# Weight chunks fetched eight ahead by a written schedule, in a two-layer attention and mixture-of-experts kernel

## Chip, cores and metric

The kernel runs on the 8 cores of one Trainium2 chip. Each core computes two of the 16 sequences and reads all weights itself. The time is the device time of the slowest core, in microseconds (us).

## What is computed

`x` is (16, 128, 256), the context `ctx_2048` too; all in float32. Four blocks are added to `x`, each on its layer norm:

```python
x = x + _L0_xattn_ref(_layernorm(x), ctx_2048, ctx_2048, gamma)   # 8 heads, head size 16, softmax over 256 channels
x = x + _L0_ffn_ref(_layernorm(x), ...)     # 16 experts, hidden 256, top 4, clipped gate * sigmoid, biases
x = x + _L1_xattn_ref(_layernorm(x), ctx_2048, ...)   # 16 heads in 8 groups, fp8 rounding of activations, q/k layer norm
x = x + _L1_ffn_ref(_layernorm(x), ...)     # causal attention (16 heads, 4 key heads, rotary), then 8 experts, hidden 512, top 2
...
gate_up = jnp.einsum('th,ehd->etd', x, gate_up_proj) + gate_up_proj_bias[:, None, :]
out = jnp.einsum('etd,edh->eth', (up + 1.0) * glu, down_proj) + down_proj_bias[:, None, :]
...
h = jax.nn.silu(xt @ w1[e]) * (xt @ w3[e])
out = out + w[:, e:e + 1] * (h @ w2[e])
```

## The kernel before, in words

**Weights.** They come in 60 chunks of 128 partitions by 1024 to 1536 columns: 0 to 15 are the experts of mixture b, 16 to 19 ("x") the projections of the context, 20 to 35 the cross attention c (two a group), 36 to 43 the causal attention d (two a group), 44 to 59 mixture e. A product of float32 quality is made of bf16 parts: an upper part (the weight rounded to bf16) and a lower part (what is left). A chunk takes three steps. `load` (L176): GpSimd issues a DMA that casts the float32 chunk into the upper buffer. `negate` (L184): ScalarE writes its negative into the lower buffer. `lower` (L195): GpSimd issues a second DMA that adds the float32 chunk to it. TensorE waits for the last. There are 16 slots of each part, and a ring of four semaphores for each kind of DMA: load n waits for the negation of chunk n-4, and from chunk 16 on until TensorE has used chunk n-16 (`used`); lower n waits for negation n and for lower n-4 to have landed. Negations are counted by one semaphore, `negated`.

**Order.** Each engine runs its own list, put together by `ticks`: in tick t every stage with lag L runs its step t-L, in the order of the list. Nothing is reordered afterwards, so an instruction that waits holds all that stand behind it. `fetch` is `lower(n)` and `load(n + 4)`. In the stages b, c, d and e, GpSimd's step u begins with the fetch of chunk FIRST + u + 4, and ScalarE's step u ends with, or holds, the negation of chunk FIRST + u + 5. In layer 0 the fetches come in the last steps only: the first load is in the fetch of step 8 of 16.

**Stages.** Layer 0's attention has 16 steps (2 sequences by 8 heads); TensorE does scores, transposition and weighted sum, ScalarE the exponentials and the copy of the transposed probabilities (L350), VectorE masks the query (L300), takes the minimum (L305) and the reciprocal (L312), and adds to `x` after every fourth head (L323), GpSimd scales the probabilities (L271). The update waits in step 3 for all small tables (`small_in`), which SyncE loads at the head. Mixture b has 16 steps, one an expert: 24 projecting products (L590), VectorE's clips, ScalarE's sigmoid (L543), GpSimd's product with it (L493), ScalarE's bf16 copy of h (L553, the first part), GpSimd's remainder (L498, the second part), 12 down products (L627) for which h's second part is needed. Its down products lag by 2 steps. Beside its end TensorE starts the context's projections (`ContextHeads`), ScalarE evacuates them (L804) with one negation behind each of the first four, and then makes the scaled tokens of c (L991). The cross attention c and the causal attention d have 16 and 8 steps; in d GpSimd's step is fetch, rotation of q, rotation of k (both L1181), and TensorE transposes q and k (L1252) when both are done; ScalarE's step u in d is copy of h-concat u-3, value u, evacuation of q and k u-1 (L1365, L1367), evacuation of probabilities u-2 (L1374), negation, exponentials u-1. Mixture e has 16 steps with a lag of 1: ScalarE's step is sigmoid (L545), first part (L553), negation; GpSimd's is fetch, second part (L498); VectorE multiplies (L738).

## Time and profile before

| what | value |
|---|---|
| time, median of 3 runs | 422.51 us (421.24 to 424.08) |
| profiled execution | 420.56 us; span of its slowest core (core 7) 418.8, of the cores 411.7 to 418.8 |
| busy | TensorE 359.1 us, ScalarE 273.6, VectorE 263.1, GpSimd 225.9 |
| DMA | 44.81 MB in 20952 packets, weights by the software queue: 43.00 MB |
| layer 0's attention / b / c / d / e | from 0 / 57 / 157 / 278 / 343 us |
| GpSimd after its first root | idle 3.41 us until 7.98, for ScalarE's upper half of the context |
| VectorE before a minimum in layer 0 | idle 1.33 to 1.41 us in most steps, for TensorE |

The profile is of one execution, on the slowest core. Each row of a timeline gives the start, the duration, the engine, the line and the operands, and in brackets how long the engine had been idle and what ended that. An instruction can start while the one before is still finishing, by some 0.1 us. [...]

### The profile page before, as it was taken

The page shows a single profiled execution, that of the slowest core. Times are in us where ns is not written, and L with a number is a line of the kernel's source. Part 1 is how long each engine was busy: PE and PEld are TensorE (multiplying, and loading weights), DVE is VectorE, ACT ScalarE, POOL GpSimd, SP SyncE. Part 2 cuts the span into 40 slices and gives each one's busy share as a digit, 9 for nine tenths or more (in the row PEclk, how much of TensorE's full clock was granted, in tenths as well). Part 3 has the DMA queues.
Part 4 walks back from the last instruction along what each step waited for, and adds up shares of the span by engine and source line. Part 5 has one row for each costly group of instructions (what it writes and reads, how often), then busy time and mean ns, then how long its engine had stood idle before and what let it go on. Part 6 is the DMA issues. An engine that isn't in the chain of part 4 may idle for free.

```text
span 418.8 us, 7974 instructions; the slowest of 8 cores (411.7 to 418.8 us)
## 1 busy us (share of the span) xinstructions
PE 359.1 (86%) x2720; PEld 277.3 (66%) x2720; DVE 263.1 (63%) x804; ACT 273.6 (65%) x626; POOL 225.9 (54%) x280
## 2 busy tenths in 40 slices
PE   7899789987799917688999997788999879998795
PEld 3566358776677405677888886536767558887683
DVE  5574246887888347779999999865647362232222
ACT  3667647877666585799999997227767526665431
POOL 4747727887697622476657664156354024664322
PEclk9999969999999976999999999999999989999997
DMA  3007999999999896868887874029988024999920
GB/s 86 13 3 101 143 155 157 154 161 153 158 157 159 110 147 96 117 82 120 123 104 108 125 106 72 1 31 149 134 119 130 19 24 73 156 156 159 151 40 26
DMA packets 20952, 44.81 MB, mean 107 GB/s; under 512 B 4384, under 2 KB 5424, under 8 KB 20912
## 3 DMA queue, kind: packets, MB, share of 16 engines
q0 software_dynamic: 17280, 43.00, 71.7%
q1 hardware_dynamic: 3632, 1.31, 1.4%
q8 instruction: 22, 0.36, 0.4%
q14 instruction: 18, 0.15, 0.1%
HBM read 87.03 MB, written 0.26 MB: 208 GB/s over the span
## 4 chain that ended last, share of the span: by engine, by line
PE 24%; DVE 21%; issue 17%; POOL 15%; DMA 14%; ACT 6%; SPq 0%; POOLq 0%; DVEq 0%; ACTq 0%
POOL ca_rstd L1173 5%; DMA w_lower<-in_e_w 4%; DVE ca_nq L1430 4%; PE ps L590 4%; DMA w_lower<-in_b_w 4%; DMA w_upper<-in_e_w 3%; DVE ca_stats L1404 3%; POOL w_lower L195 3%; PE ps L1239 3%; PE ps L1260 3%; PE ps L370 3%; DVE m_hid L724 2%; POOL m_hT L498 2%; DMA w_upper<-in_b_w 2%; PE ps L392 2%
## 5 line engine op out<-in xcount | busy, mean ns | idle before, releaser
L184 ACT ACTIVATE w_lower<-w_upper 128x1536 bf16<-128x1536 bf16 (+2 forms) x60 | 82.4, 1373 | 23.9 <-DMA w_upper<-in_b_w 9.9
L590 PE MATMUL ps<-m_XT,w_upper 128*128 128x256 bf16 x512 | 89.1, 280 | 10.3 <-DMA w_lower<-in_b_w 6.7
L590 PE MATMUL ps<-m_XT,w_lower 128*128 128x256 bf16 x256 | 71.4, 279 | 0.0
L590 PEld LDWEIGHTS ps<-m_XT,w_upper 128*128 128x128 bf16 x512 | 50.2, 100 | 21.1 <-DMA w_lower<-in_b_w 9.4
L498 POOL TENSOR_TENSOR m_hT<-m_hid,m_hT 128x512 bf16<-128x512 f32 x32 | 39.3, 1228 | 30.2 <-ACT m_hT L553 30.0
L627 PE MATMUL ps<-w_upper,m_hT 128*128 128x256 bf16 x256 | 44.3, 275 | 4.2 <-POOL m_hT L498 4.0
L738 DVE TENSOR_TENSOR m_hid<-ps,m_sig 128x512 f32<-128x512 f32 x16 | 11.1, 691 | 49.1 <-ACT m_sig L545 49.1
L1239 PE MATMUL ps<-w_upper,ct_xs 128*128 128x256 bf16 (+1 forms) x256 | 36.3, 258 | 2.3 <-DVE ct_xs L1018 2.3
L553 ACT ACTIVATE m_hT<-m_hid 128x512 bf16<-128x512 f32 x32 | 20.1, 629 | 24.0 <-DVE m_hid L738 12.2
L627 PE MATMUL ps<-w_lower,m_hT 128*128 128x256 bf16 x128 | 35.2, 275 | 0.0
L1153 POOL TENSOR_TENSOR ca_prob<-ca_prob,ca_rsum 128x512 f32<-128x512 f32 x16 | 16.8, 1050 | 32.9 <-DVE ca_rsum L1462 32.9
L1173 POOL TENSOR_TENSOR ca_rstd<-ca_var,half 128x6 f32<-128x6 f32 x16 | 22.0, 1376 | 21.2 <-DVE ca_var L1422 21.2
L724 DVE TENSOR_SCALAR m_hid<-m_hid 128x512 f32<-128x512 f32 x16 | 25.2, 1578 | 12.5 <-ACT m_hid L530 12.5
L627 PEld LDWEIGHTS ps<-w_upper,m_hT 128*128 128x128 bf16 x256 | 24.5, 98 | 9.8 <-POOL m_hT L498 7.0
L1239 PE MATMUL ps<-w_lower,ct_xs 128*128 128x256 bf16 (+1 forms) x128 | 29.8, 257 | 0.0
L1361 ACT ACTIVATE ca_qk<-ps,cs_hw 128x256 f32<-128x256 f32 (+1 forms) x64 | 27.8, 540 | 2.5 <-PE ps L1252 2.5
L590 PEld LDWEIGHTS ps<-m_XT,w_lower 128*128 128x128 bf16 x256 | 25.7, 100 | 3.5
L1239 PEld LDWEIGHTS ps<-w_upper,ct_xs 128*128 128x128 bf16 x256 | 23.8, 102 | 6.1 <-DVE ct_xs L1018 1.9
L493 POOL TENSOR_TENSOR m_sig<-m_gate,m_sig 128x512 f32<-128x512 f32 x16 | 22.5, 1409 | 7.8 <-ACT m_sig L543 7.8
L1350 ACT ACTIVATE ca_prob<-ps,ca_nmax 128x128 f32<-128x128 f32 x64 | 22.9, 380 | 5.6 <-DVE ca_nmax L1455 5.1
L1181 POOL TENSOR_TENSOR da_nq<-da_ra,da_rb 128x512 f32<-128x512 f32 (+1 forms) x16 | 13.9, 893 | 20.7 <-DVE da_rb L1446 20.7
L271 POOL TENSOR_TENSOR a_prob<-a_prob,a_rsum 128x512 f32<-128x512 f32 x16 | 17.2, 1076 | 11.5 <-DVE a_rsum L312 11.5
(233 smaller groups left out, 955.2 us busy)
## 6 DMA issues: line engine op xcount, KB each, us to landing
w_upper<-in_b_w POOLq DMA_DIRECT2D x16, 384.0 KB, 14.0
w_lower<-in_b_w POOLq DMA_DIRECT2D x16, 384.0 KB, 14.7
w_upper<-in_e_w POOLq DMA_DIRECT2D x16, 384.0 KB, 8.4
w_lower<-in_e_w POOLq DMA_DIRECT2D x16, 384.0 KB, 10.3
w_upper<-in_c_w POOLq DMA_DIRECT2D x16, 320.0 KB, 10.4
w_lower<-in_c_w POOLq DMA_DIRECT2D x16, 320.0 KB, 6.5
w_upper<-in_d_w POOLq DMA_DIRECT2D x4, 384.0 KB, 7.7
w_lower<-in_d_w POOLq DMA_DIRECT2D x4, 384.0 KB, 6.8
```

The costliest lines, as they stand in the source:

```text
L184: act.activation(self.parts[1][:, s, cols], self.parts[0][:, s, cols], ACT.Copy, scale=-1.0).then_inc(self.negated, 1)
L271: pool.tensor_tensor(prob[:, s], prob[:, s], rsum[:, s, :, None].to_broadcast([P, DC, D]), ALU.mult).then_inc(prob_ok, 1)
L493: pool.tensor_tensor(sig[:, s, :], gate[:, s, :], sig[:, s, :], ALU.mult).then_inc(glu_ok, 1)
L498: pool.tensor_tensor(hT[:, s, 1].rearrange("p f t -> p (f t)"), hid[:, s, :], hT[:, s, 0].rearrange("p f t -> p (f t)"), ALU.subtract).the ...
L553: act.activation(hT[:, s, 0].rearrange("p f t -> p (f t)"), hid[:, s, :], ACT.Copy).then_inc(h_hi, 1)
L590: mm = pe.matmul(GU[:, 2 * (u % 2) + half, blocks(f)], w.part(a, FIRST + u, at, at + P), XT[:, b, ch, :], start=(ch == 0 and (a, b) == PRO ...
L627: mm = pe.matmul(OUT[:, e % 2 * B + t, 0:D], hT[:, u % 2, b, f, t * P:(t + 1) * P], w.part(a, FIRST + u, at, at + D), start=(part == 0 and ...
L724: dve.tensor_scalar(hid[:, s, :], hid[:, s, :], 7.0, -7.0, ALU.min, ALU.max).then_inc(clip_ok, 1)
L1173: pool.tensor_tensor(rstd[:, p, :], var[:, p, :], k.half[:, 0:NH], ALU.pow).then_inc(rstd_ok, 1)
L1239: mm = pe.matmul(QKV[:, bank, lo * P:hi * P], tokens(which, xpart, ch, b), weights, start=(ch == 0 and (wpart, xpart) == PRODUCTS[0]), sto ...
L1350: ins = act.activation(prob[:, p, h, :], S[:, h * P:(h + 1) * P], ACT.Exp, bias=nmax[:, p, h:h + 1], scale=-1.0, accum_out=sums[:, p, h:h ...
L1361: ins = act.activation(qk[:, p, a:b, :].rearrange("p h d -> p (h d)"), TQ[:, a // 4, a % 4 * P:(a % 4 + b - a) * P], ACT.Identity, bias=hw ...
```

## The change

The constant `AHEAD = 4` gives way to `BEFORE = 8`. Loads of chunks 0 to 3 are issued on GpSimd at the head, behind the first root; fetches 0 to 7 (lower n, load n + 4) come in every second step of layer 0. VectorE negates chunks 0 to 7 in those steps and chunk 8 after its last update; ScalarE negates none in layer 0 and from chunk 9 on, where it first waits for VectorE's nine. In b and x everything is shifted by four chunks. In c, d and e three tables (`LOADS`, `LOWERS`, `NEGATES`) say which chunks are loaded, completed and negated in which step; -1 stands for the normalization ahead of the stage. Ring, slots, sizes and the number of transfers are unchanged.

```diff
--- before.py
+++ after.py
@@ -140,8 +140,24 @@
     RING = 4
-    AHEAD = 4
     LEAD = 4
+    BEFORE = 8
+    LOADS = {
+        "c": {**{u: [32 + u] for u in range(4)}, **{u: [27 + u] for u in range(9, 16)}},
+        "d": {-1: [43, 44], 0: [45, 46], 1: [47], 2: [48, 49], 3: [50], 4: [51], 5: [52], 6: [53], 7: [54]},
+        "e": {-1: [55, 56], 0: [57], 1: [58], 2: [59]},
+    }
+    LOWERS = {
+        "c": {**{u: [28 + u] for u in range(8)}, 13: [36], 14: [37], 15: [38]},
+        "d": {-1: [39, 40], 0: [41, 42], 1: [43], 2: [44, 45], 3: [46], 4: [47], 5: [48], 6: [49], 7: [50]},
+        "e": {-1: [51, 52], **{u: [53 + u] for u in range(7)}},
+    }
+    NEGATES = {
+        "c": {**{u: [29 + u] for u in range(7)}, 11: [36], 12: [37], 13: [38], 14: [39], 15: [40]},
+        "d": {0: [41, 42], 1: [43, 44], 2: [45], 3: [46, 47], 4: [48], 5: [49], 6: [50], 7: [51]},
+        "e": {-1: [52], **{u: [53 + u] for u in range(7)}},
+    }
     def __init__(self, k):
...
@@ -166,8 +182,6 @@
     def load(self, pool, n):
-        if not 0 <= n < len(self.chunks):
-            return
         r, (s, cols) = n % self.RING, self.cols(n)
...
@@ -175,19 +189,23 @@
         pool.dma_start(self.parts[0][:, s, cols], self.chunks[n]).then_inc(self.upper_in[r], 16)
+    def negate_on_vector(self, dve, n):
+        s, cols = self.cols(n)
+        dve.wait_ge(self.upper_in[n % self.RING], 16 * (n // self.RING + 1))
+        dve.tensor_scalar(self.parts[1][:, s, cols], self.parts[0][:, s, cols], -1.0, None,
+                          ALU.mult).then_inc(self.negated, 1)
     def negate(self, act, n):
-        if not 0 <= n < len(self.chunks):
-            return
         s, cols = self.cols(n)
+        if n == self.BEFORE + 1:
+            act.wait_ge(self.negated, n)
         act.wait_ge(self.upper_in[n % self.RING], 16 * (n // self.RING + 1))
...
     def lower(self, pool, n):
-        if not 0 <= n < len(self.chunks):
-            return
         r, (s, cols) = n % self.RING, self.cols(n)
...
@@ -197,6 +215,17 @@
         self.load(pool, n + self.LEAD)
+    def planned(self, pool, tag, u):
+        for n in self.LOWERS[tag].get(u, ()):
+            self.lower(pool, n)
+        for n in self.LOADS[tag].get(u, ()):
+            self.load(pool, n)
+    def negate_planned(self, act, tag, u):
+        for n in self.NEGATES[tag].get(u, ()):
+            self.negate(act, n)
     def part(self, which, n, lo, hi):
...
@@ -255,6 +284,8 @@
         root(0)
+        for n in range(w.LEAD):
+            w.load(pool, n)
         pool.wait_ge(k.ctx_hi, 1)
...
@@ -272,7 +303,8 @@
         def fetch(u):
-            w.fetch(pool, u - (STEPS - w.AHEAD))
+            if u % 2 == 0:
+                w.fetch(pool, u // 2)
         later = lambda u: root(u) if u else None
...
@@ -326,7 +358,13 @@
                 k.cross.make(dve)
-        ticks(STEPS, [(-1, measure), (-1, query), (0, minimum), (1, reciprocal), (1, cross_scales), (5, update)])
+        def negate(u):
+            if u % 2 == 0:
+                w.negate_on_vector(dve, u // 2)
+        ticks(STEPS, [(-1, measure), (-1, query), (0, minimum), (1, reciprocal), (1, cross_scales), (3, negate),
+                      (5, update)])
+        w.negate_on_vector(dve, w.BEFORE)
     @block.scalar
...
@@ -349,9 +387,7 @@
                            ACT.Copy).then_inc(evac_ok, 1)
-        def negate(u):
-            w.negate(act, u - (STEPS - w.AHEAD - 1))
-        ticks(STEPS, [(1, exps), (3, evacuate), (3, negate)])
+        ticks(STEPS, [(1, exps), (3, evacuate)])
     @block.tensor
...
@@ -479,6 +515,7 @@
             pool.memset(mv[:], 0.0).then_inc(consts, 1)
+            w.planned(pool, tag, -1)
         for g in range(B):
...
@@ -499,12 +536,17 @@
         def fetch(u):
-            w.fetch(pool, FIRST + u + w.AHEAD)
+            if m.clipped:
+                w.fetch(pool, w.BEFORE + u)
+            else:
+                w.planned(pool, tag, u)
         ticks(STEPS, [(0, fetch), (1, second_part), (0, glu)] if m.clipped else [(0, fetch), (0, second_part)])
...
         act.wait_ge(k.small_in, k.SMALL)
+        if rms:
+            w.negate_planned(act, tag, -1)
         act.wait_ge(turned, 1)
...
@@ -552,7 +594,10 @@
         def negate(u):
-            w.negate(act, FIRST + u + w.AHEAD + 1)
+            if m.clipped:
+                w.negate(act, w.BEFORE + u + 1)
+            else:
+                w.negate_planned(act, tag, u)
         ticks(STEPS, [(1, first_part), (0, gates), (0, up), (0, negate)] if m.clipped
...
@@ -822,7 +867,7 @@
                 if f < self.CHUNKS:
-                    w.negate(act, FIRST + f + w.AHEAD + 1)
+                    w.negate(act, FIRST + f + w.BEFORE + 1)
     def after_norm(self):
@@ -832,14 +877,14 @@
     def fetch(self, pool, i):
-        self.w.fetch(pool, self.FIRST + i + self.w.AHEAD)
+        self.w.fetch(pool, self.FIRST + i + self.w.BEFORE)
...
-def double_norm(k: Kernel, tag, first, second, scope, src_ok, heads=None):
+def double_norm(k: Kernel, w: Weights, tag, first, second, scope, src_ok, heads=None):
@@ -861,6 +906,8 @@
             heads.fetch(pool, 0)
+        else:
+            w.planned(pool, tag, -1)
         for j in range(1 if first is None else 2):
...
@@ -978,7 +1025,7 @@
         heads.after_moe()
-        TP, turned, _ = double_norm(k, "c", None, buf.norm, scope, src_ok, heads)
+        TP, turned, _ = double_norm(k, w, "c", None, buf.norm, scope, src_ok, heads)
         heads.after_norm()
...
@@ -1039,7 +1086,7 @@
         fin_ok, hi_ok, self.lo_ok = k.sems("dt", "fin_ok hi_ok lo_ok")
-        TP, turned, first_norm = double_norm(k, "d", *norms, scope, src_ok)
+        TP, turned, first_norm = double_norm(k, w, "d", *norms, scope, src_ok)
         cols = lambda g: slice(g * P, (g + 1) * P)
...
@@ -1182,7 +1229,7 @@
         def fetch(u):
-            w.fetch(pool, FIRST + u + w.AHEAD)
+            w.planned(pool, tag, u)
         if cross:
...
@@ -1374,7 +1421,7 @@
         def negate(u):
-            w.negate(act, FIRST + u + w.AHEAD + 1)
+            w.negate_planned(act, tag, u)
         def concat(u):
...
```

## Rows read from the trace of the kernel before

**Rows 1.** Busy time of the engines in mixture b and cross attention.
```profile
57.20:131.30 74.10, 65.87 (x555) 54.55 (x554) 58.33 (x100) 50.42 (x79) 55.66 (x59) 0.96 1.06 157
...
169.50:253.60 84.10, 76.45 (x703) 68.52 (x700) 77.23 (x359) 78.62 (x222) 53.59 (x56) 1.00 0.80 112
```

**Rows 2.** Timeline of ScalarE at layer 0's end and b's start.
```profile
47.06 1.48 ACT L184 ACTIVATE w_lower<-w_upper 128x1536 bf16<-128x1536 bf16 x1 [0.69 <-DMA w_upper<-in_b_w]
...
48.45 0.58 ACT L350 ACTIVATE a_probT<-ps 128x512 f32<-128x512 f32 x1
...
53.13 1.49 ACT L184 ACTIVATE w_lower<-w_upper 128x1536 bf16<-128x1536 bf16 x1 [4.10 <-DMA w_upper<-in_b_w]
```

**Rows 3.** Timeline of ScalarE, mixture b and the tokens of the cross attention.
```profile
71.45 0.63 ACT L553 ACTIVATE m_hT<-m_hid 128x512 bf16<-128x512 f32 x1 [1.40 <-DVE m_hid L730]
...
97.59 0.63 ACT L553 ACTIVATE m_hT<-m_hid 128x512 bf16<-128x512 f32 x1 [1.02 <-DVE m_hid L730]
...
135.42 0.63 ACT L553 ACTIVATE m_hT<-m_hid 128x512 bf16<-128x512 f32 x1 [0.84 <-DVE m_hid L730]
...
150.17 3.75 ACT L991 ACTIVATE m_gate<-ps,cs_norm 128x256 bf16<-128x256 f32 x8
```

**Rows 4.** Timeline of GpSimd after b, and DMA issues of 160 to 200 us.
```profile
137.83 0.82 POOL L176 DMA_DIRECT2D w_upper<-in_c_w  x1
...
w_upper<-in_c_w POOLq DMA_DIRECT2D x6, 320.0 KB, 7.2
```

**Rows 5.** Groups of VectorE by form, 128x1024 bf16.
```profile
L920 DVE TENSOR_SCALAR m_gate<-m_gate 128x1024 bf16<-128x1024 bf16 x2 | 0.8, 422 | 9.5 <-ACT m_gate L991 9.5
```

**Rows 6.** Timelines of ScalarE, GpSimd and TensorE in the causal attention.
```profile
280.33 1.05 ACT L184 ACTIVATE w_lower<-w_upper 128x1024 bf16<-128x1024 bf16 x1
...
284.36 1.49 ACT L184 ACTIVATE w_lower<-w_upper 128x1536 bf16<-128x1536 bf16 x1
...
280.95 1.68 POOL L1181 TENSOR_TENSOR da_nq<-da_ra,da_rb 128x512 f32<-128x512 f32 x2 [2.06 <-DVE da_rb L1446]
...
282.96 0.71 PE L1252 MATMUL ps<-ident,da_nq 128*128 128x128 f32 x5
...
287.85 0.71 PE L1252 MATMUL ps<-ident,da_nq 128*128 128x128 f32 x5
...
293.96 0.71 PE L1252 MATMUL ps<-ident,da_nq 128*128 128x128 f32 x5
```

**Rows 7.** Waits, and timelines of ScalarE and GpSimd, in the mixture e.
```profile
PEld ps L590 <- DMA w_lower<-in_e_w: 4.5, 4, 1.7
...
370.70 0.60 ACT L545 ACTIVATE m_sig<-ps 128x512 f32<-128x512 f32 x1 [0.57 <-PE ps L590]
...
372.59 1.47 ACT L184 ACTIVATE w_lower<-w_upper 128x1536 bf16<-128x1536 bf16 x1
...
374.63 0.60 ACT L545 ACTIVATE m_sig<-ps 128x512 f32<-128x512 f32 x1 [0.57 <-PE ps L590]
...
374.35 0.89 POOL L195 DMA_DIRECT2D w_lower<-in_e_w  x1 [0.40 <-ACT w_lower L184]
...
374.95 0.84 POOL L176 DMA_DIRECT2D w_upper<-in_e_w  x1
...
376.69 1.15 POOL L498 TENSOR_TENSOR m_hT<-m_hid,m_hT 128x512 bf16<-128x512 f32 x1 [0.90 <-ACT m_hT L553]
```

**Rows 8.** Timeline of TensorE at the end of the kernel.
```profile
413.41 0.39 PE L627 MATMUL ps<-w_upper,m_hT 128*128 128x256 bf16 x2 [2.00 <-POOL m_hT L498]
...
414.09 0.63 PE L627 MATMUL ps<-w_upper,m_hT 128*128 128x256 bf16 x2
```

**Rows 9.** Timeline of VectorE in layer 0, and the page's DMA queues.
```profile
23.74 0.46 DVE L323 SCALAR_TENSOR_TENSOR x<-ps,s_gamma,x 64x256 f32<-64x256 f32 x1
...
q0 software_dynamic: 17280, 43.00, 71.7%
...
q1 hardware_dynamic: 3632, 1.31, 1.4%
```

## The prediction, made before the result was known

> **What bounds the kernel now.** I read the busy time of the engines by stage first [rows 1], then who waits for the weights, then the chain through the few places where weights and computation meet. The reader is to see that the DMA engines are full over the whole first mixture of experts (share 1.06 at 157 GB/s), while in the cross attention VectorE is busy 77.2 of 84.1 us, with a DMA share of 0.80. So the weights can set the pace in the first and not in the second. Three places pay for weights today. At the end of layer 0's attention ScalarE waits for an upper chunk before it negates it: once 0.69 us ahead of the last step's copy, once 4.10 us ahead of the transposed tokens [rows 2]. In the mixture b, ScalarE's first-part copies come 4.36 us apart from 71.45 to 97.59 (26.14/6) and 4.73 apart from there to 135.42 (37.83/8) [rows 3]: the engines' own pace, then the DMA's. After it, ScalarE negates four chunks between its evacuations, and the activations of the cross tokens (L991) start only at 150.17, 14.75 us after the last copy [rows 3, 4]. In the last mixture TensorE waits 4.5 us for lower chunks, in 4 waits [rows 7].
>
> **The head, layer 0's attention.** Four loads now stand behind the first root on GpSimd, which sits idle there waiting for ScalarE's half of the context, so their issue is covered. From then on one lower and one load follow every second step: 768 KB per pair, about 5.0 us at 157 GB/s [rows 1]. The weights so start some 27 us earlier than the first load of today. The negations of chunks 0 to 7 go from ScalarE to VectorE. A bf16 tensor_scalar of 128x1024 takes 422 ns [rows 5], a chunk of 1536 thus about 0.6 us (an estimate by columns); it lies after the reciprocal, where VectorE waits for TensorE in most steps (1.3 to 1.4 us in the table above). ScalarE's negations, 1.48 us each, leave; of them the last steps pay. Without the one at 47.06, and its wait of 0.69, the last copy can start about 2.1 us earlier, and two stretched steps give 0.5 back. Against it stands the ninth negation, which VectorE runs after its last update and before the statistics of b: +0.6, on the path. At b's start the negation at 53.13 (1.49 us) stood before the transposed tokens; 1.1 to 1.4 of it goes [rows 2]. Sum: -2.6 + 0.6 - 1.2 = -3.2. I add +0.5 for the context load, which now shares the engines with weights; nothing in the trace shows that mix, so its bounds are 0 and 1.5, and I stay near zero because that load is issued before the weights are.
>
> **Mixture b.** Lower n+8 still waits only for the negation of the step before, so GpSimd's order is as it was. With eight chunks in hand the DMA's pace is not met: 5.0 us a chunk against 4.36, over 16 steps, is 10 us of 27 gained. What goes is the stretch, 8 x (4.73 - 4.36) = -3.0 [rows 3]. Next late is the loop through GpSimd, ScalarE and VectorE.
>
> **Between b and c.** The fourth negation there is of chunk 28, whose load is issued where chunk 24's is today, 2.4 us after the last copy (137.83 against 135.42). The backlog is gone by then, so it lands in about the 7.2 us of the steady stage [rows 3, 4], and with the negation (1.2) and the evacuation (0.6) ScalarE reaches L991 at 2.4 + 7.2 + 1.8 = 11.4 us instead of 14.75: -3.3. Bounds: -5 (landing in 5.5) and 0 (a backlog as today). Cross attention itself gives nothing: VectorE holds it [rows 1]. The four issues that move ahead of d's root fall into a long wait of GpSimd for VectorE: nothing.
>
> **The causal attention d.** Here the schedule adds a wait. Negations 41 and 42 are in ScalarE's step 0, and lowers 41 and 42 in GpSimd's step 0, ahead of the two rotations of that step; today a lower waits for the negation of the step before. The same holds for chunks 43 (step 1), 45 (step 2) and 46 (step 3). Behind the waiting GpSimd stand the rotations, and for them waits TensorE's transposition of q and k (L1252). Step 0: ScalarE starts 41 at 280.33 (1.05 us), then 42 (1.49) until 282.8; GpSimd sees it 0.3 later, issues lower 42 and two loads (0.6 each), and rotates for 1.68: the transposition starts at 286.6, not at 282.96: +3.6 [rows 6]. Step 1: from the transposition to the start of the negation 1.40, then 1.05 + 0.3 + 1.2 of issues + 1.7 = 5.7, against the 4.89 of today between 282.96 and 287.85: +0.9. Step 2: about 2.0 until the negation (a second evacuation goes first), 1.49 + 0.3 + 1.8 + 1.7 = 7.3 against 6.11: +1.2. Step 3: +0.1. Sum +5.8, bounds 4 and 7.5.
>
> **The last mixture e.** ScalarE's negation of chunk 53+u and GpSimd's lower of the same chunk are both in step u, and the lower stands ahead of the second part of h, for which the down products wait. Today the second part follows ScalarE's copy at once. Now it comes after the negation (1.47), the 0.29 until the lower, and 0.6 for the issue: 374.95, where it would start some 0.15 after the negation's start of 372.59; +2.2 a step; with a load in steps 0 to 2, +2.8 [rows 7]. Today the second part is ready 3.4 us after the end of the step's projections (374.63 is its sigmoid, 0.2 after; 377.84 its end) and TensorE comes to it after 3.93 (the sigmoids' distance), so 0.5 is to spare. The step after a delayed one rides free, since its projections were pushed back too: steps 0, 2, 4 and 6 pay, with 2.8, 6.2 - 3.93 = 2.3, and 5.6 - 3.93 = 1.7 twice: +8.5. The waits for lower chunks, 4.5 us, go. Net +4.0. Two lowers and two loads ahead of e's root end about when its variance is ready: +0.2. If ScalarE or GpSimd were the engines that had the time, this would cost nothing; they have the time, but not in this order.
>
> **The clock.** TensorE was granted half its clock right after an idle stretch of 2.0 us at the end: two matmuls take 0.63 us at 414.09 and 0.39 at 413.41 [rows 8]. The new waits leave it idle 3.6 us once in d, and 2.8 and 2.3 us in e. Each fall costs between 0 and 2.6 us: the 24 of a step's 36 products that are projections take 3.93 x 24/36 = 2.6 at full speed, and twice that at half. I take 1.5 in all, bounds 0 and 6, nearer the low end because b ran at a mean clock of 0.96 in spite of its own waits [rows 1].
>
> **The sum** on the profiled execution (420.56 us, span 418.8): -3.2 + 0.5 - 3.0 - 3.3 + 5.8 + 4.0 + 0.2 + 1.5 = +2.5, 423.1. That execution lay 1.95 below the median of 422.51, so the median to come is 425.0.
>
> **Rivals.** (1) The order of lower and negation in d and e costs little, because a delayed step is caught up: then only the gains stand, -9.0, plus the 4.5 of e, hence 409 to 415 for what the gains carry. For it: all four stalls are real waits for weights. Against it: TensorE has only 0.5 us to spare in e, and d's delays are sums of instructions that stand behind each other. 0.16. (2) The small tables. GpSimd's loads now start while SyncE is still issuing some sixteen small tables, and VectorE's update at 23.74 is the first to need all of them [rows 9]. A weight packet takes 0.28 us (71.7% of 16 engines over 418.8 us, 17280 packets). If every small packet waits for one weight packet, some 2300 of the 3632, 144 an engine, need 40 us: the tables come at 46, the attention stands for 22 us: 447. It decides from the point where they land after 24 us. [...] No row here shows two loaded queues side by side, so I give the stall 0.08. (3) The clock falls at most of the new gaps, in d and e: +4 more, 429. 0.20. (4) DMA stays behind and the lead is used up, as b's demand is what it was: the waits stay in b, -3 only of the gains, 432. Against it: 27 us of head start. 0.06.
>
> **How the numbers follow.** Forecast 425 with 0.50, its own range 420 to 430. The range for 8 in 10 reaches to rival 3 and into rival 1: 414 to 432. About 1% (4.2 us) is what a measurement of this kernel can tell. Faster by over 1% (under 418.3) is rival 1 and the low tail of the forecast: 0.20. Slower by over 1% (over 426.7): rivals 2 to 4 (0.34) less what of rival 3 stays under, and a tail of the forecast: 0.36. Within: 0.44.
>
> **What would show it.** Right: no ScalarE wait for an upper chunk before 130 us; copies 4.3 to 4.4 us apart all through b; L991 some 10 us earlier; GpSimd waiting for ScalarE's L184 ahead of its rotations in d's first four steps, the transpositions about 3.6, 0.9 and 1.2 us later; GpSimd's second part 2.2 us after ScalarE's copy in e's first seven steps, and waits of TensorE for GpSimd in every second. Wrong: an update of layer 0 that starts well after 24 us; a DMA share under 0.9 in b with waits left; transpositions of d on today's distances.

## The result: slower, 444.2 us against 422.1

The changed kernel takes 444.23 us (median of 4 runs, 443.25 to 453.84), the kernel before 422.1 us on the same chip (421.24 to 424.08). The ratio is 1.0515, 95% interval 1.0469 to 1.0562. The forecast of 425.0 and its range of 414 to 432 missed it. In the execution of 453.84 us the cores of one die were granted a mean clock of 0.861 to 0.915 (the others 0.942 to 0.953), and the kernel before had such an execution too (443.98 us, its median there 421.7); the ratios are taken without them. The second rival, the small tables, is what happened at the head, and behind it the order in d and e and the clock cost more than their terms.

The page of the changed kernel, first its span and TensorE's and the DMA's slices, then the two data queues (packets, MB, share of 16 engines):

```profile
span 442.8 us, 7975 instructions; the slowest of 8 cores (424.4 to 442.8 us)
...
PE   6853989999998937789999987858999786788995
...
DMA  6992899799999897675234662579999266785000
...
q0 software_dynamic: 17280, 43.00, 68.5%
q1 hardware_dynamic: 3632, 1.31, 1.7%
```

TensorE's third and fourth slices (22 to 44 us) hold a hole that layer 0 had not had; the DMA engines are full in it and then empty.

I compared the two executions by landmarks of the program: the update of layer 0, the first and the last of b's copies, the cross tokens, the transpositions of c and d, the sigmoids of e. Each line is the time between two landmarks, so that a delay is counted once:

| from, to | before | after | change | predicted |
|---|---|---|---|---|
| start, first copy of b | 66.53 | 79.46 | +12.9 | -2.7 |
| first to last copy of b | 68.89 | 64.85 | -4.0 | -3.0 |
| last copy, cross tokens | 14.75 | 12.24 | -2.5 | -3.3 |
| cross tokens, last transposition of c | 105.41 | 105.07 | -0.3 | 0 |
| to the first transposition of d | 27.38 | 32.24 | +4.9 | +3.6 |
| d, first to last transposition | 40.88 | 45.79 | +4.9 | +2.2 |
| to the first sigmoid of e | 23.65 | 23.89 | +0.2 | +0.2 |
| e, first to last sigmoid | 62.66 | 71.38 | +8.7 | +4.0 |
| last sigmoid, end | 8.65 | 7.88 | -0.8 | 0 |
| the clock, all stages | | in the lines above | | +1.5 |
| sum | 418.8 | 442.8 | +24.0 | +2.5 |

Two of the landmarks of the kernel before, the last update of layer 0 and the first copy of b:

```profile
50.17 0.49 DVE L323 SCALAR_TENSOR_TENSOR x<-ps,s_gamma,x 64x256 f32<-64x256 f32 x1 [5.58 <-PE ps L392]
...
66.53 0.63 ACT L553 ACTIVATE m_hT<-m_hid 128x512 bf16<-128x512 f32 x1 [0.29 <-DVE m_hid L730]
```

**The head.** VectorE's timeline around the first update, and the landing of the table it waited for (issues: KB, then us from issue to landing; SyncE issued it at 17.46):

```profile
25.44 0.15 DVE L344 RECIPROCAL a_rsum<-a_sums 128x2 f32<-128x2 f32 x1
40.10 0.48 DVE L355 SCALAR_TENSOR_TENSOR x<-ps,s_gamma,x 64x256 f32<-64x256 f32 x1 [14.51 <-DMA s_b_db<-in_b_db]
```

```profile
s_e_chan<-in_e_chan SPq DMA_DIRECT2D x1, 2.0 KB, 12.3
s_b_db<-in_b_db SPq DMA_DIRECT2D x1, 16.0 KB, 22.5
```

The update answers to the one at 23.74 [rows 9]. In the kernel before that last table was issued at 11.57 and took 3.0 us; so 5.9 us of the delay lie in SyncE's own issues, which come later beside the weights, and 19.5 in the landing. All engines stand behind VectorE, and the clock falls from 1.00 to 0.50 (windows: busy us and number of instructions of TensorE, its weight load, VectorE, ScalarE, GpSimd; granted clock as a share of full speed; busy share of the DMA engines; GB/s written):

```profile
25.00:30.00 5.00, 2.97 (x15) 1.54 (x13) 0.59 (x2) 1.77 (x6) 2.52 (x5) 1.00 1.07 155
30.00:35.00 5.00, 0.00 (x0) 0.00 (x0) 0.00 (x0) 0.00 (x0) 0.00 (x0) 0.63 0.99 149
35.00:40.00 5.00, 0.00 (x0) 0.00 (x0) 0.00 (x0) 0.00 (x0) 0.00 (x0) 0.50 0.15 26
40.00:45.00 5.00, 4.05 (x11) 2.60 (x12) 4.75 (x17) 2.11 (x8) 2.19 (x3) 0.51 0.02 5
```

On the other cores the first update came between 26.5 and 39.7 us. The two where VectorE did not stand for the table, cores 2 and 6, have spans of 431.1 and 424.4, the two shortest.

**Mixture b and the cross tokens.** ScalarE, answering to [rows 3]:

```profile
79.46 0.63 ACT L595 ACTIVATE m_hT<-m_hid 128x512 bf16<-128x512 f32 x1 [0.29 <-DVE m_hid L775]
...
144.31 0.63 ACT L595 ACTIVATE m_hT<-m_hid 128x512 bf16<-128x512 f32 x1 [0.85 <-DVE m_hid L775]
...
154.90 1.27 ACT L204 ACTIVATE w_lower<-w_upper 128x1280 bf16<-128x1280 bf16 x1 [4.30 <-DMA w_upper<-in_c_w]
...
156.55 3.76 ACT L1038 ACTIVATE m_gate<-ps,cs_norm 128x256 bf16<-128x256 f32 x8
```

The copies are 4.32 us apart from end to end (64.85 / 15): the engines' own pace. One wait for an upper chunk is left, the fourth negation's before the cross tokens.

**The causal attention d.** ScalarE, GpSimd and TensorE in its first step, answering to [rows 6]:

```profile
287.33 2.42 ACT L204 ACTIVATE w_lower<-w_upper 128x1024 bf16<-128x1024 bf16 x2
...
288.69 0.91 POOL L213 DMA_DIRECT2D w_lower<-in_d_wo  x1 [4.54 <-ACT w_lower L204]
290.06 0.85 POOL L213 DMA_DIRECT2D w_lower<-in_d_w  x1 [0.46 <-ACT w_lower L204]
290.62 1.40 POOL L190 DMA_DIRECT2D w_upper<-in_e_w  x2
291.71 2.00 POOL L1228 TENSOR_TENSOR da_nq<-da_ra,da_rb 128x512 f32<-128x512 f32 x2
...
293.86 1.10 PE L1299 MATMUL ps<-ident,da_nq 128*128 128x128 f32 x5 [3.73 <-POOL da_nq L1228]
...
301.62 0.71 PE L1299 MATMUL ps<-ident,da_nq 128*128 128x128 f32 x5
...
309.06 0.74 PE L1299 MATMUL ps<-ident,da_nq 128*128 128x128 f32 x5 [1.47 <-POOL da_nq L1228]
```

The chain is there as written: two negations, two lowers, two loads, two rotations, and only then the transposition. The five products take 1.10 us where they took 0.71: the granted clock was 0.51 from 294 to 298 and 0.64 from 298 to 302.

**The last mixture e.** ScalarE, GpSimd and TensorE, then TensorE's window behind the gap, answering to [rows 7]:

```profile
366.88 0.58 ACT L587 ACTIVATE m_sig<-ps 128x512 f32<-128x512 f32 x1
...
377.06 0.60 ACT L587 ACTIVATE m_sig<-ps 128x512 f32<-128x512 f32 x1 [6.84 <-PE ps L635]
...
367.28 0.92 POOL L213 DMA_DIRECT2D w_lower<-in_e_w  x1 [10.88 <-ACT w_lower L204]
367.88 0.88 POOL L190 DMA_DIRECT2D w_upper<-in_e_w  x1
368.44 1.50 POOL L535 TENSOR_TENSOR m_hT<-m_hid,m_hT 128x512 bf16<-128x512 f32 x1
...
370.00 0.61 PE L672 MATMUL ps<-w_upper,m_hT 128*128 128x256 bf16 x2 [3.87 <-POOL m_hT L535]
...
370.00:374.00 4.00, 4.00 (x19) 2.87 (x20) 0.00 (x0) 0.22 (x1) 2.56 (x3) 0.50 0.95 147
```

TensorE did 19 entries of work in 4 us, where a full window at clock 1.00, 386 to 390 us, has 39. The distances of the sigmoids are 3.34, 10.18, 3.93, 6.57, 3.93, 6.00, 3.93, 5.99 and then 3.93: every second one pays up to the eighth, and the four that paid for the DMA before (5.12, 4.92, 5.22, 4.54) are gone. The waits of the page say it in one line each (total, times, longest):

```profile
POOL w_lower L213 <- ACT w_lower L204: 66.3, 28, 12.6
...
PEld ps L672 <- POOL m_hT L535: 22.5, 21, 4.2
```

### The profile page after: what moved, and what is told of

The parts are those of the page before. It is cut to its first block, busy times and chain, and to the rows that moved or that the text cites. A ratio compares the mean times of both kernels' runs of the same rounds, so it can differ in the third digit from the quotient of the medians.

```text
span 442.8 us, 7975 instructions; the slowest of 8 cores (424.4 to 442.8 us)
## 1 busy us (share of the span) xinstructions
PE 366.8 (83%) x2720; PEld 281.8 (64%) x2720; DVE 270.0 (61%) x813; ACT 262.2 (59%) x617; POOL 228.7 (52%) x280
## 4 chain that ended last, share of the span: by engine, by line
DVE 21%; PE 20%; POOL 20%; issue 19%; ACT 8%; DMA 7%; SPq 4%; POOLq 0%; DVEq 0%; ACTq 0%
PE ps L635 6%; DMA s_b_db<-in_b_db 5%; POOL w_lower L213 4%; POOL ca_rstd L1220 4%; DVE ca_nq L1477 4%; POOL m_hT L535 3%; PE ps L672 3%; DVE ca_stats L1451 3%; SPq L89 3%; DVE m_hid L769 3%; POOL w_upper L190 3%; POOL m_sig L530 2%; PE ps L1344 2%; PE ps L1307 2%; DVE ca_y L1516 2%
## 5 line engine op out<-in xcount | busy, mean ns | idle before, releaser
L635 PE MATMUL ps<-m_XT,w_upper 128*128 128x256 bf16 x512 | 91.1, 283 | 0.2 <-DVE m_XT L724 0.2
L635 PE MATMUL ps<-m_XT,w_lower 128*128 128x256 bf16 x256 | 72.4, 283 | 0.0
L204 ACT ACTIVATE w_lower<-w_upper 128x1536 bf16<-128x1536 bf16 (+2 forms) x51 | 68.8, 1356 | 4.4 <-DMA w_upper<-in_c_w 4.3
L635 PEld LDWEIGHTS ps<-m_XT,w_upper 128*128 128x128 bf16 x512 | 52.0, 102 | 8.5 <-DVE m_XT L724 0.7
L535 POOL TENSOR_TENSOR m_hT<-m_hid,m_hT 128x512 bf16<-128x512 f32 x32 | 40.7, 1271 | 27.1 <-ACT m_hT L595 27.0
L213 POOL DMA_DIRECT2D w_lower<-in_e_w x16 | 15.3, 959 | 50.9 <-ACT w_lower L204 50.9
L672 PEld LDWEIGHTS ps<-w_upper,m_hT 128*128 128x128 bf16 x256 | 23.6, 99 | 25.3 <-POOL m_hT L535 22.5
L1220 POOL TENSOR_TENSOR ca_rstd<-ca_var,half 128x6 f32<-128x6 f32 x16 | 21.7, 1359 | 22.4 <-DVE ca_var L1469 22.4
L406 PE MATMUL ps<-ctxn,a_qm 128*128 128x256 f32 x64 | 18.6, 418 | 15.4 <-DVE a_qm L332 15.4
L1286 PE MATMUL ps<-w_lower,ct_xs 128*128 128x256 bf16 (+1 forms) x128 | 29.8, 257 | 0.0
L587 ACT ACTIVATE m_sig<-ps 128x512 f32<-128x512 f32 x16 | 9.5, 596 | 34.1 <-PE ps L635 34.1
L769 DVE TENSOR_SCALAR m_hid<-m_hid 128x512 f32<-128x512 f32 x16 | 21.6, 1348 | 12.1 <-ACT m_hid L572 12.1
L302 POOL TENSOR_TENSOR a_prob<-a_prob,a_rsum 128x512 f32<-128x512 f32 x16 | 19.8, 1251 | 17.3 <-DVE a_rsum L344 17.3
```

What stands on the lines that cost most here:

```text
L204: act.activation(self.parts[1][:, s, cols], self.parts[0][:, s, cols], ACT.Copy, scale=-1.0).then_inc(self.negated, 1)
L213: pool.dma_start(self.parts[1][:, s, cols], self.chunks[n], accum_op=ALU.add).then_inc(self.lower_in[r], 16)
L302: pool.tensor_tensor(prob[:, s], prob[:, s], rsum[:, s, :, None].to_broadcast([P, DC, D]), ALU.mult).then_inc(prob_ok, 1)
L406: mm = pe.matmul(S[:, u % SLOTS, c * D:(c + 1) * D], qm[:, u % SLOTS, c * P:(c + 1) * P], ctxn[:, b, :], start=True, stop=True)
L535: pool.tensor_tensor(hT[:, s, 1].rearrange("p f t -> p (f t)"), hid[:, s, :], hT[:, s, 0].rearrange("p f t -> p (f t)"), ALU.subtract).the ...
L635: mm = pe.matmul(GU[:, 2 * (u % 2) + half, blocks(f)], w.part(a, FIRST + u, at, at + P), XT[:, b, ch, :], start=(ch == 0 and (a, b) == PRO ...
```

## The experiments

The kernel before took 421.7 us (median) on the chip of the first four runs and 418.1 on that of the next three, so kernels of different batches are compared by their ratio to the kernel before, which ran beside each. The changed kernel stands at 1.0515.

### The tables first

```diff
-        for n in range(w.LEAD):
-            w.load(pool, n)
...
         def fetch(u):
-            if u % 2 == 0:
-                w.fetch(pool, u // 2)
+            if u == 0:
+                pool.wait_ge(k.small_in, k.SMALL)
+                for n in range(w.LEAD):
+                    w.load(pool, n)
+            if u in w.EARLY:                      # (4, 5, 7, 8, 10, 11, 13, 14)
+                w.fetch(pool, w.EARLY.index(u))
```

VectorE's `negate` follows the same tuple.

> The changed kernel, but the first four loads wait for all small tables (in GpSimd's tick 4 of layer 0, where they had landed at about 14.6 us in the kernel before); the eight fetches and VectorE's negations follow in later steps. Theory A (the stall at the first update is made by the weights that run beside the tables): the update of layer 0 is back at about 24 us, the stall of 14.5 us and the half clock behind it are gone, nothing else changes: 444 - 15.5 = 428 to 430, and b still runs at 4.3 us a step. Rival B (the stall belongs to VectorE's negations, or to loads as such, not to the tables): the update stays late, 440 or more. Rival C (the head start is too short now, the lead is used up): the update is in time but ScalarE or VectorE waits for upper chunks at layer 0's end, 433 to 438.

Measured: 438.56 us, ratio 1.0392 (1.0339 to 1.0445). The last table lands 2.4 us after its issue and the first update is at 24.92: the stall was made by the weights. But only 1.2% came back, since rival C holds too. VectorE at the end of layer 0:

```profile
50.99 0.56 DVE L196 TENSOR_SCALAR w_lower<-w_upper 128x1536 bf16<-128x1536 bf16 x1 [4.12 <-DMA w_upper<-in_b_w]
...
55.90 0.56 DVE L196 TENSOR_SCALAR w_lower<-w_upper 128x1536 bf16<-128x1536 bf16 x1 [3.83 <-DMA w_upper<-in_b_w]
```

With loads from 14.6 us on the lead is short, and chunks 7 and 8 are waited for. The first copy of b is at 71.06, between the 66.53 of before and the 79.46 of after; the cross tokens come 15.0 us after the last copy.

### Issues behind the computation

```diff
-            ticks(STEPS, [(0, fetch), (0, rotate(0)), (0, rotate(1))])
+            ticks(STEPS, [(0, rotate(0)), (0, rotate(1)), (0, fetch)])
...
-        ticks(..., if m.clipped else [(0, fetch), (0, second_part)])
+        ticks(..., if m.clipped else [(0, second_part), (0, fetch)])
```

> The changed kernel, but GpSimd issues its DMAs of a step behind its computation: in d behind both rotations, in e behind the second part of h. The three tables are as in the changed kernel. Theory A (lowers that wait for a negation of their own step hold the rotations and the second part): d's first transposition comes 4.9 us earlier, its next steps 4.9 in sum, and e's stretched steps (6.0, 2.6, 2.1, 2.1) go: -9.8 and -13, while e's waits for lower chunks stay away: 444 - 22 = 421 to 423. Rival B (the delay only moves: a lower issued later lands later, and TensorE waits for the weights instead): 432 or more, with waits of the weight load for w_lower in d or e. Rival C (only part is due to the order; the clock, or ScalarE's own order, holds the rest): 427 to 431.

Measured: 427.56 us, ratio 1.0145 (1.0095 to 1.0195). In e theory A holds to the number: from first to last sigmoid 58.58 us instead of 71.38, which is also 4.08 under the kernel before. In d the first two distances are back at 4.89 and 6.11, and the third is 13.79 instead of 6.62. ScalarE waits there:

```profile
301.02 1.48 ACT L204 ACTIVATE w_lower<-w_upper 128x1536 bf16<-128x1536 bf16 x1 [4.64 <-DMA w_upper<-in_e_w]
```

It is chunk 45, loaded in step 0 (now at 289.54, behind the rotations) and negated in step 2. The transposition that follows comes 13.79 us after the one before:

```profile
299.73 0.71 PE L1299 MATMUL ps<-ident,da_nq 128*128 128x128 f32 x5
...
313.52 0.71 PE L1299 MATMUL ps<-ident,da_nq 128*128 128x128 f32 x5
```

The written schedule left no room for the later load; the 7.2 us are the main part of why this run missed its 421 to 423. The first transposition of d gave back 3.7 of its 4.9 (28.51 us from the last one of c, against 32.24 and 27.38). The time lies in rival C's range, but what is left comes from a new wait and not from the parts that C names.

### Both, and with a semaphore for gamma

> Both edits of the two runs before in one kernel. Theory A (two separate faults of an otherwise gaining change): the two add up, 444 - 15.5 - 22 = 406 to 408, ratio to the kernel before 0.962 to 0.967. Rival B (with both stalls gone the DMA engines become the bound, since a stall gave them time to catch up): waits for upper or lower chunks come back in b or e, 411 to 418. Rival C: no better than the kernel before, 420 or more.

Measured: 422.77 us, ratio 1.0013 (0.9982 to 1.0043), no measurable difference from the kernel before. The two repairs add up (1.2% and 3.7% against 5.0%), but each brought its own new wait: 20.1 us from the last update to b's first copy (16.4 before), 13.66 in d. By its time this is rival C, though the gains are there: the new waits eat them.

```diff
-                dve.wait_ge(k.small_in, k.SMALL)
+                dve.wait_ge(k.gamma_in, 16)
...
         def cross_scales(u):
-            if u == STEPS // 2:
+            if u == STEPS - 1:
                 k.cross.make(dve)
```

The weights start at the head again, and the issues stay behind the computation.

> Issues behind the computation as in the second run; the weights start at the head as in the changed kernel, but the update of layer 0 waits for gamma alone (its own semaphore), and the scales of the cross attention, the next user of the tables, are made in the last step of layer 0 (about 48 us) instead of after step 8. Theory A (a small packet waits for one weight packet, so the tables come at 26 to 40 us whatever else runs): nobody waits for them, 405 to 407, a little below the third run because the weights start 10 us earlier. Rival B (the last table lands only when the weight queue runs empty, which in the changed kernel the stall itself brought about): the queue never runs empty now, VectorE stands at the scales or at b's start until it does, 412 or more, up to 430.

Measured: 416.82 us, ratio 0.9842 (0.9778 to 0.9906). The first update is at 25.36, but the stall has only moved to the next user of the tables:

```profile
51.21 0.20 DVE L998 RECIPROCAL cs_inv<-s_c_in_scale 128x8 f32<-128x8 f32 x1 [7.59 <-DMA s_b_db<-in_b_db]
```

```profile
48.00:50.00 2.00, 1.84 (x9) 0.81 (x9) 0.00 (x0) 0.00 (x0) 0.00 (x0) 1.00 1.09 161
50.00:52.00 2.00, 0.45 (x3) 0.00 (x0) 0.79 (x9) 0.00 (x0) 0.00 (x0) 1.00 0.99 135
```

The table took 29.8 us. The DMA engines were full when it landed, so it did not need an empty queue, as rival B said in its strict form; nor did it come at 26 to 40 us whatever else ran, as theory A said. Over the cores of this run it took 5.5 to 29.8 us.

The traces show what it waited for. These are the packets of the two queues, q0 with the weights and q1 with SyncE's loads (packets, MB, share of 16 engines), in the changed kernel from 8 to 18 us and in this run from 31 to 51:

```profile
q0 software_dynamic: 525, 1.46, 98.5%
q1 hardware_dynamic: 567, 0.05, 7.9%
...
q0 software_dynamic: 1122, 3.06, 104.2%
q1 hardware_dynamic: 58, 0.01, 0.6%
```

In the first stretch, with most of the tables under way, there is about one small packet for each packet of the weights' queue (567 against 525). In the last 20 us it is 58 small packets, where the weights' queue has 70 an engine (1122 / 16). The trace has start, length and size of every packet. The 58 begin with the last of c_hw and come in the order in which SyncE issued the tables, in runs of eight of one size with one of 4 bytes behind: 16 bytes (d_chan), twice 512 (d_cos, d_sin), 64, 32, 16 (the tables of e), and last one of 1024 (b_db). Of the gaps between their starts 51 are over 0.1 us, and 42 of these 0.23 to 0.38 us long; in 48 of the 51 a weight packet of 3072 bytes fills the gap, its start within 0.02 us of the small packet's end and its end within 0.02 us of the next one's start. With the weight packets shifted in time by up to 3 us, the same test finds 8 of 51 on average and 13 at most. Eight packets are a sixteenth of a table of 128 rows, so this looks like one engine of the 16; the trace does not name the engines, and that part is inferred. So the packets show the first half of theory A, one weight packet behind each small one, and by the inference the last table is late because it stands last in such a line.

### Another last table

```diff
-            for n in names[1:]:
+            for n in [names[1], names[-1], *names[2:-1]]:
```

> The changed kernel, but SyncE issues the table that landed last (the down biases of b, 16 rows of 1 KB) directly behind gamma. In the changed kernel it landed at 39.96 us on the profiled core and at 26 to 39 on the others, the table before it (e_chan) at 29.2 on the profiled core, up to 22 us after its issue on others. Theory A (a few rows in few engines' queues suffer most; the order of the tables matters): on the slowest core the update starts by about 30 us instead of 40, and 4 to 9 us come back, 435 to 440. Rival B (whatever is last in SyncE's queue is starved by the weights): the last of the remaining tables lands as late as before, no change, 442 to 446.

Measured: 441.85 us, ratio 1.0546 (1.0502 to 1.0589), the changed kernel's within the intervals. Rival B: now e_chan is last, and the update waits for it on all eight cores (first updates at 31.0 to 38.7). It is not the only late one: the table issued before it took 16.6 to 22.4 us on six of the cores. That fits the packets of the fourth run, where the tables came in the order of their issue: the last one stands behind all the others, whichever it is.

```profile
37.99 0.47 DVE L355 SCALAR_TENSOR_TENSOR x<-ps,s_gamma,x 64x256 f32<-64x256 f32 x1 [13.01 <-DMA s_e_chan<-in_e_chan]
```

### The order alone, in the kernel before

> The kernel before, with GpSimd's DMA issues behind its computation in d and e, as in the second run. Theory A (the order of issue and computation matters only where a lower waits for a negation of its own step; before, it waits for one of the step before): within 0.5% of the kernel before, the waits for lower chunks in e (4.5 us) stay. Rival B (GpSimd's issues ahead of its computation cost time in themselves, so that part of what the second run gained has nothing to do with the change): faster by 1% or more, 418 or less. Rival C (lowers issued later land later, the waits in e grow): slower by 1%.

Measured: 423.13 us, ratio 1.0102 (1.0062 to 1.0142): rival C. e takes 66.76 us instead of 62.66, and the waits for chunks there grow, those of TensorE's weight load for lower chunks from 4.5 to 8.9 us, and those of ScalarE for upper chunks from 5.7 to 12.0:

```profile
ACT w_lower L184 <- DMA w_upper<-in_e_w: 12.0, 7, 2.0
```

In d it changes nothing (40.87 us). So the order by itself gains nothing; in these runs it gains where a lower waits for a negation of its own step, and only with chunks in hand.

### All repairs

```diff
-        "d": {-1: [43, 44], 0: [45, 46], 1: [47], 2: [48, 49], 3: [50], ...     # LOADS
+        "d": {-1: [43, 44], 0: [45, 46], 1: [47], 2: [48], 3: [49, 50], ...
-        "d": {-1: [39, 40], 0: [41, 42], 1: [43], 2: [44, 45], 3: [46], ...     # LOWERS
+        "d": {-1: [39, 40], 0: [41, 42], 1: [43], 2: [44], 3: [45, 46], ...
-        "d": {0: [41, 42], 1: [43, 44], 2: [45], 3: [46, 47], ..., 7: [51]},    # NEGATES
+        "d": {0: [41, 42], 1: [43], 2: [44], 3: [45, 46], ..., 7: [50, 51]},
```

> The fourth run (own semaphore for gamma, issues behind the computation), with the down biases of b issued behind gamma and with the pairs of d's tables spread: load, lower and negate one chunk a step where the changed kernel has a pair in steps 1 and 2, so that three steps lie between the load of a chunk and its negation. Theory A (the 7.1 us that the fourth run still loses in d's step 2 to 3, 13.2 instead of 6.6, come from chunk 45, which is negated two steps after a load that the new order issued later): d runs on 4.9, 6.1 and 6.6 us again, 416.8 - 6.6 = 410, and another 2 to 4 if no table is waited for in layer 0: 406 to 410, ratio 0.963 to 0.972. Rival B (the DMA engines are the bound in d, whatever the order): a wait of 3 us or more for an upper chunk comes back in another step, 413 to 417.

Measured: 409.75 us, ratio 0.9774 (0.9735 to 0.9812). d runs at 4.89, 6.10 and 6.62 again, 40.87 us in all: theory A for the schedule. The wait for the tables stayed (8.1 us for e_chan, at 52.06), which fits the part of the ratio that is missing (theory A had 0.963 to 0.972).

### Waiting for the tables in groups

```diff
+        own = {"gamma": self.gamma_in, **{n: self.b_in for n in ("b_db", "b_rw", "b_rb", "b_chan", "b_bias")}}
...
-                sp.dma_start(...).then_inc(self.small_in, 16)
+                sp.dma_start(...).then_inc(own.get(n, self.small_in), 16)
...
+        @block.vector                    # between b and c
+        def _(dve):
+            k.cross.make(dve)
```

> The seventh run, but the small tables are waited for in groups: gamma alone by the update of layer 0, the five tables of b (issued next) by b, and all others by c, d and e; the scales of the cross attention are made between b and c, where VectorE waits for ScalarE anyway. In the seventh run VectorE stood 8.1 us before those scales, for a table that landed at about 52 us, and the last update of layer 0 came at 53.75 us instead of 50.17. Theory A (the tables cost only through who waits for them; the mix with the weights costs nothing itself): last update at 50 to 51, first copy of b at 66 to 67, everything behind as in the seventh run: 3 to 3.5 us less, 406 to 407, ratio 0.968 to 0.972. Rival B (the wait was hidden: with it gone VectorE waits for upper chunks 7 and 8, as in the first run): no change, 409 to 410, ratio 0.976 to 0.979.

Measured: 407.82 us, ratio 0.9735 (0.9706 to 0.9765), the best of all and the only one with neither fault. The expectation was a little too good: 0.968 to 0.972. No wait for a table is left, and the first copy of b is at 64.30, 2.2 before the kernel before's. The step from the run before (0.4% by the ratios, whose intervals overlap) is not sure by the times; the spans of the two profiled executions are 410.0 and 406.4.

```profile
50.04 0.49 DVE L357 SCALAR_TENSOR_TENSOR x<-ps,s_gamma,x 64x256 f32<-64x256 f32 x1 [4.36 <-PE ps L426]
```

### Work in the gap

```diff
+            if rms and u == 0:
+                k.keep_clock(pe, 12)
             pe.wait_ge(h_lo, u + 1)
```

> The changed kernel, but TensorE runs 12 products on constant data (about 0.28 us each, 3.3 us) in the gap ahead of the first down product of e, where it stood 3.87 us. They end before the second part is ready, so by themselves they cost nothing. Theory A (of the 6.0 us that the second distance of e's sigmoids grew, 10.18 against 4.16, about 3.1 are the wait and the rest is the half clock granted right after it): the distance falls to 7.0 to 7.5 us and the granted clock stays at 1.00. Rival B (the wait alone makes it, the products behind it being pushed back twice): it stays at 9.5 to 10.2.

One profiled execution of the changed kernel with the filler. ScalarE and TensorE, and TensorE's window around the gap:

```profile
363.42 0.58 ACT L587 ACTIVATE m_sig<-ps 128x512 f32<-128x512 f32 x1
370.69 0.60 ACT L587 ACTIVATE m_sig<-ps 128x512 f32<-128x512 f32 x1 [3.93 <-PE ps L635]
...
362.51 2.75 PE L102 MATMUL ps<-still 128*128 128x512 bf16 x12
366.55 0.39 PE L674 MATMUL ps<-w_upper,m_hT 128*128 128x256 bf16 x2 [1.28 <-POOL m_hT L535]
...
360.00:376.00 16.00, 13.46 (x109) 10.22 (x106) 2.70 (x5) 8.28 (x10) 6.93 (x9) 1.00 0.66 93
```

Theory A: the distance is 7.27 instead of 10.18, the granted clock 1.00 from 360 to 376. It is 7.25 to 7.27 on all eight cores, where the changed kernel had 8.54 to 10.18. So of the 6.0 us that this step grew, 3.1 are the wait and 2.9 the clock; on the other cores the clock took 1.3 to 2.9 in this step. Where it took less, the next paying step took more: on the five cores with 8.54 to 8.66 the fourth distance is 8.2 instead of 6.57, where the wait alone makes 6.40 (six cores of this run). So the half clock of the first two gaps of e cost about 3 us on seven of the eight cores, and 1.8 on the eighth. The later distance that had no filler is 6.4 us on six cores and 8.07 on two, with the clock at 0.75 behind it on the profiled one: whether a gap of some 2.3 us lets the clock fall was not the same on all.

## Why the prediction was wrong, point by point

- **The head** ("that load is issued before the weights are", +0.5, and the tables left to rival 2 at 0.08). This is the step that failed most: +12.9 for -2.7. The prediction had the mechanism, one weight packet for every small packet, the place and nearly the size (tables at 46, stall 22; measured 40 and 14.5), and gave it little weight because no row showed two loaded queues side by side. Measured here, the last table took 22.5 us beside the weights and 3.0 without them; 567 small packets ran beside 525 of the weights, and in the fourth run one weight packet filled 48 of the 51 gaps between small ones. A mechanism with a full working and no row against it deserved more than 0.08.
- **The gain of the head itself** (-3.2 + 0.5) came out near the mark, -2.2 in the kernel that waits for its tables in groups, but by luck, since it is made up otherwise than the prediction wrote. The context load lost 1.6 us there (8.88 against 7.28) and the first update 2.3. Both came back by the last update (50.04 against 50.17), where the prediction had 2.6 less, and the way from there to b's first copy gained 2.1, where it had +0.6 - 1.2.
- **Mixture b** (-3.0): right, -4.0. No wait for weights, the pace is the engines'. **b to c** (-3.3): right in kind, -2.5; the load of chunk 28 was issued 2.4 us after the last copy as written, and took 8.2 us to land instead of 7.2.
- **d** (+5.8): the chain was right and its size was not, +9.8. The transposition of step 0 came 3.9 us later counted from the first value copy (287.16 to 293.86 against 280.16 to 282.96); another 1.0 lies before it, where TensorE's last products of c ran at 0.42 us each instead of 0.27, at a granted clock of 0.50 (277.3 to 279.0 us) instead of 1.00 (271.2 to 272.6 before). TensorE had stood 1.65 us before them in both kernels; why the clock fell in one of them only is open. Step 1 cost 2.9 for 0.9, since TensorE itself was late with its projections at a clock of 0.51 to 0.64; step 2 1.3 for 1.2; step 3 0.9 for 0.1.
- **e** (+8.5 - 4.5): the pattern was right (steps 0, 2, 4, 6 pay, the others ride free, the DMA's waits go: -4.1). The four paid 6.0, 2.6, 2.1 and 2.1 for 2.8, 2.3, 1.7 and 1.7. The three small excesses of 0.35 would fit if TensorE had some 0.15 us to spare and not 0.5, but 0.17 of the first is the clock (6.57 against 6.40), and no run shows the rest. The large one is mostly the clock's 2.9.
- **The clock** (+1.5 in all): in the first gap of e alone it cost 2.9 on the profiled core, at the end of c 1.0, and in d's step 1 about 2. The last is an estimate, from 2.9 measured less the 0.9 of the chain. The fall that the prediction read at the end of the kernel before was to 0.51 (414.0 to 418.8 us), and the falls in d and e were as deep (0.51 and 0.50). Drawing the size from b's mean of 0.96, a stage without gaps of 4 us, was the error; one fall in e cost even more than the bound of 2.6 that the prediction gives.

## What to carry to other kernels

Before bulk transfers are moved ahead, list every small transfer issued in the same stretch, count its rows, and see who waits for all of them on one semaphore; wait for what is needed, in the order in which it is needed. In a list that runs in order, an issue that waits for another engine's work of the same step stands behind the computation of that step, and the chunks must then be loaded a step earlier. In this kernel a gap of 4 us of TensorE was to be priced at the gap plus about three us of half clock (3.1 to 3.2 on seven cores, 1.8 on one), part of it behind the next gap, and twelve products in the gap took 1.3 to 2.9 us of that away in its step.

## What the runs showed of the hardware that I had not expected

- Small loads of SyncE's queue took turns with the weight packets, about one small packet for one weight packet (567 against 525; 48 of 51 gaps filled by one weight packet in the fourth run). A table took 1.7 to 4.3 us in the kernel before, over all cores. Beside the weights those in the middle mostly took 8 to 13 us on the profiled core and up to 23.0 on others, and the last one, of 16 KB, 8.0 to 22.5 over the cores and 29.8 at most in the fourth run. Between 18 and 20 us of the changed kernel, with only 57 weight packets, 991 small ones ran. SyncE's issues stretched too, from 0.43 us each to 3.72 at most in the changed kernel, over all cores.
- A bf16 negation of 128x1536 on VectorE takes 0.54 us alone, and took 2.25 while GpSimd worked on two-operand products, the first of them already running. The one at 23.34, with such a product beginning 0.15 us after it, took 0.53. Why it did is not shown, since no run takes GpSimd's products away:

```profile
16.71 1.34 POOL L302 TENSOR_TENSOR a_prob<-a_prob,a_rsum 128x512 f32<-128x512 f32 x1
17.86 1.32 POOL L302 TENSOR_TENSOR a_prob<-a_prob,a_rsum 128x512 f32<-128x512 f32 x1
17.36 2.25 DVE L195 TENSOR_SCALAR w_lower<-w_upper 128x1536 bf16<-128x1536 bf16 x1
...
43.00 0.54 DVE L195 TENSOR_SCALAR w_lower<-w_upper 128x1536 bf16<-128x1536 bf16 x1
```

- Twelve products on constant data in a gap of about 4 us kept the granted clock at 1.00 behind it and gave back 1.3 to 2.9 us in that step.
